# Turns of the identity on TensorE in idle stretches of the first and last graphs of a four-layer graph network

## The chip, the cores and the metric

The kernel runs on one core of a Trainium2 chip. The core has five engines with queues of their own: TensorE (PE; its weight loads are listed as PEld), VectorE (DVE), ScalarE (ACT), GpSimd (POOL) and SyncE (SP, which issues most transfers). The metric is the device time of one execution in microseconds, as the median of several runs. A profile is one execution of the program, with every instruction's start and duration.

## The reference

There are 32 graphs of 256 nodes with 256 features each. Every graph goes through four layers, and each layer adds its result to the running features:

```python
h = maximum(layernorm(x), 0); x = x + L0(h, adj)   # one head, softmax over a masked sum of two columns
h = maximum(layernorm(x), 0); x = x + L1(h, adj)   # eight heads: q k^T, masked softmax, times v, relu, times Wo
h = maximum(layernorm(x), 0); x = x + L2(adj, h)   # two attention layers: four heads, elu, then one head
h = maximum(layernorm(x), 0); x = x + L3(h, adj)   # one head, the features themselves as values
return x
```

All of it is 32-bit floating point.

## The kernel before

Each graph is cut into steps with short names. A step belongs to one engine: TensorE's steps are matrix products and transposes, VectorE's the masked scores and sums, ScalarE's the exponentials and copies out of PSUM, GpSimd's the normalising and the masks. Up to four graphs are in flight at a time, each in one of four slots of buffers.

The order is written out. `TIMES` gives each step a planned time within its graph, `START` the start of each graph, and `OWN` gives the first four and last four graphs planned times of their own. `turns(who)` sorts an engine's steps of all graphs by planned time, and that is the order in which the engine's queue is filled. Nothing is reordered at run time. A step that is not ready holds up all that stands behind it on its engine.

The PSUM is eight banks. The planner walks through TensorE's order and gives each step in `FILLS` one or two banks, and notes in `emptied` which earlier steps have to have read these banks. In TensorE's loop, `wait_for_bank(name, g)` waits for those readers first. Behind that come the step's own waits for its data, and then its matmuls. The last matmul of a step raises a semaphore for the readers.

TensorE's steps that the prediction names are, in the order of one graph:

- `hT0`, `hT1`, `hT2` (line 532): four transposes each of the normalised features of a layer; `mt` (line 526): the mask turned over, in bf16.
- `pj0` (line 506) the first layer's product with its weights, `rw0` (line 500) two transposes that spread a column, `ou0` (line 546) attention times values. Behind `ou0` stand the sum and the second layer's normalising on other engines, and then `hT1`.
- `tz0` to `tz3` (line 494): transposes of the second layer's weights of two heads each, once GpSimd has scaled them (line 423). ScalarE copies them out of the bank (line 713). VectorE's scores of the heads four to seven (line 858) wait for `tz0` and `tz1`.
- `xl0`, `xl1` (line 595) the third layer's product, `tz2_0`, `tz2_1` (line 494) its transposes, `s2_0`, `s2_1` (line 613) its sums, `pj3` (line 622).
- `rw3`, `rw4` (line 500), `tz2b`, `tz3b` (line 494), `ou3`, `ou4` (line 513): spread, transposes and sums of the last two attention steps. `z3` is VectorE's step that reads the bank of `rw3`.

In graph 0 the first steps of TensorE stand in this order: `hT0`, `mt`, `pj0`, `rw0`, `ou0`, and then graph 1's `hT0`.

Of the steps' banks, three matter here. The bank of `tz1` of graph 1 is that which ScalarE empties in copying `tz0` of graph 1. The bank of `tz2b` of graph 31 is that which `z3` of graph 31 reads. The bank of `tz0` of graph 0 is free once two of VectorE's score steps have read it.

A matmul of 32-bit operands is two MATMUL instructions in the trace (so a step of four products shows as eight), and a transpose is one.

Of the kernel before, what the change touches and what calls it, by code (L numbers as in the profile page):

```python
# [17 lines left out]
def four_graph_layers(nc, x, adj, w0, a0, wq, wk, wv, wo, w1, att_src1, att_dst1, b1, w2, att_src2,  # L18
# [4 lines left out]
    P = 128  # L23
# [16 lines left out]
    with ExitStack() as ctx:  # L40
        def sb(name, shape, dt=fp32):
            return ctx.enter_context(nc.sbuf_tensor(name, shape, dt))
# [12 lines left out]
        ident = sb("ident", [P, P])  # L55
# [55 lines left out]
        ps = ctx.enter_context(nc.psum_tensor("ps", [P, 8, 512], fp32))  # L111

        def halves(b):
# [133 lines left out]
        }  # L247

        ONE, TWO = 1, 2
# [22 lines left out]
        def turns(who):  # L272
            for _, g, _, name in sorted((planned(name, g), g, tau[name], name) for name, _ in TIMES[who] for g in range(G)):
                if g == 0 or name not in ONCE:
                    yield name, g
# [14 lines left out]
        for name, g in turns("PE"):  # L290
            now, mine = planned(name, g), []
            emptied[name, g] = []
            for n, taker in FILLS.get(name, ()):
                if n == TWO:
                    b = min((b for b in range(0, 8, 2) if b not in mine and b + 1 not in mine),
                            key=lambda b: max(free_at[b], free_at[b + 1]))
                else:
# [3 lines left out]
                    b = min((b for b in range(8) if b not in mine), key=rank)  # L301
# [18 lines left out]
        def bank(name, g, i=0):  # L320
            return banks[name, g][i]
# [159 lines left out]
        def _(engine):  # L481
            pe = Asks(engine)
            mm, tr = nc.tensor.matmul, nc.tensor.transpose
# [3 lines left out]
            def wait_for_bank(name, g):  # L487
                for taker, before in emptied[name, g]:
                    pe.wait_ge(steps_of[taker][before % len(SLOTS)], at[taker, before])
# [27 lines left out]
            for name, g in turns("PE"):  # L517
                s = g % len(SLOTS)
                wait_for_bank(name, g)
                b = bank(name, g) if name in FILLS else None  # L520
                if name == "mt":
                    pe.wait_ge(pool_steps[s], at["masks", g])
                    to = ps[:, b, :].bitcast(bf16)
# [50 lines left out]
                elif name in ("su0", "su1"):  # L574
                    f = int(name[-1])
                    b = bank("su0", g)
# [370 lines left out]
```

## Time and profile before

| what | value |
|---|---|
| median of 3 runs | 1365.28 us (1363.33 to 1366.87) |
| the profiled execution | 1365.02 us |
| its span, first to last instruction | 1363.3 us |
| TensorE busy | 1280.3 us, 94% |
| VectorE, ScalarE, GpSimd busy | 69%, 75%, 63% |
| mean granted clock of TensorE | 0.987 |

The span is split into 40 slices of 34 us on the page, with a digit for each engine's busy tenths and for TensorE's granted clock (9 is full). A timeline gives groups of like instructions with their start, the time from the first's start to the last's end, and in brackets the engine's idle time ahead and what ended it. The view of stretches gives each engine's busy time between two times, and the granted clock there. The chain of work that ended last is followed back from the last instruction.

### The profile page before, as it was taken

The numbers are of one execution on the slowest core, as the hardware profiler recorded it, in microseconds if no ns is written. First come the engines' busy times: TensorE is split into PE (matmuls) and PEld (weight loads), VectorE is DVE, ScalarE is ACT, GpSimd is POOL, SyncE is SP. The second block draws the span as 40 slices with busy tenths as digits, with TensorE's granted clock in tenths as the row PEclk, the third lists the DMA queues.
The fourth block names the chain that finished last, engine by engine and source line by source line (L and its number), as shares of the span: only waits on it lengthen the run. The fifth ranks groups of instructions, "written<-read, shape, count | busy, mean of one in ns | idle before, by whom it ended". The sixth has DMA issues, their size and how long they took to land.

```text
span 1363.3 us, 26382 instructions
## 1 busy us (share of the span) xinstructions
PE 1280.3 (94%) x8384; PEld 1038.9 (76%) x8384; DVE 936.2 (69%) x3896; ACT 1017.6 (75%) x2785; POOL 858.4 (63%) x1873
## 2 busy tenths in 40 slices
PE   4789999999999999999999999999999999999875
PEld 3577888788888878888787888878788887877654
DVE  3466767677777767777777777777777777667653
ACT  2578777778877777887777788777778877778741
POOL 4456666666666667676666767666676766676531
PEclk9999999999999999999999999999999999999977
DMA  6000000000000000000000000000000000000000
GB/s 196 1 1 1 25 24 2 24 25 25 24 25 24 1 25 24 25 24 25 22 3 24 25 25 25 24 22 4 25 24 25 24 25 16 9 24 9 1 0 31
DMA packets 30266, 30.92 MB, mean 23 GB/s; under 512 B 1968, under 2 KB 29744, under 8 KB 30128
## 3 DMA queue, kind: packets, MB, share of 16 engines
q1 hardware_dynamic: 28544, 27.53, 6.4%
q10 hardware_dynamic: 1584, 1.71, 0.6%
q8 instruction: 67, 1.10, 0.3%
q14 instruction: 71, 0.58, 0.2%
HBM read 20.84 MB, written 8.39 MB: 21 GB/s over the span
## 4 chain that ended last, share of the span: by engine, by line
PE 84%; ACT 9%; DVE 3%; issue 2%; POOL 2%; DMA 1%; SPq 0%; POOLq 0%; DVEq 0%
PE ps L494 14%; PE ps L506 11%; PE ps L595 9%; PE ps L622 8%; PE ps L554 8%; PE ps L613 8%; PE ps L513 7%; PE ps L583 5%; PE ps L567 4%; PE ps L546 4%; PE ps L500 3%; ACT z L719 2%; PE ps L532 2%; ACT z L649 2%; ACT hT L677 2%
## 5 line engine op out<-in xcount | busy, mean ns | idle before, releaser
L423 POOL TENSOR_SCALAR z<-z,rec 128x256 f32<-128x256 f32 x768 | 355.1, 485 | 130.4 <-DVE rec L869 99.2
L725 ACT ACTIVATE z<-z,neg_max 128x256 f32<-128x256 f32 x512 | 254.3, 502 | 15.5 <-DVE neg_max L858 14.0
L494 PE MATMUL ps<-ident,z 128*128 128x128 f32 x1792 | 240.4, 278 | 25.0 <-POOL z L423 12.3
L858 DVE CUSTOM_DVE_ANT_0 z<-ps,mask_n 128x256 f32<-128x256 f32 x512 | 186.2, 419 | 95.9 <-PE ps L567 90.5
L494 PEld LDWEIGHTS ps<-ident,z 128*128 128x128 f32 x1792 | 204.3, 143 | 60.4 <-POOL z L423 17.3
L793 DVE CUSTOM_DVE_ANT_0 z<-ps,mask_t 128x256 f32<-128x256 f32 x384 | 141.2, 417 | 23.7 <-PE ps L500 21.4
L649 ACT ACTIVATE z<-z,cols 128x256 f32<-128x256 f32 x320 | 137.6, 497 | 12.4 <-DVE neg_max L800 10.2
L713 ACT ACTIVATE pT<-ps 128x1024 f32<-128x1024 f32 x128 | 129.0, 1010 | 8.5 <-PE ps L494 7.3
L719 ACT ACTIVATE z<-z,neg_max 128x256 f32<-128x256 f32 x256 | 126.5, 496 | 1.1
L406 POOL TENSOR_SCALAR var_eps<-mean_var 128x2 f32<-128x2 f32 x128 | 24.8, 194 | 159.1 <-DVE mean_var L825 154.0
L613 PE MATMUL ps<-pT,val 128*128 128x256 f32 x512 | 122.3, 384 | 1.8 <-DVE pT L878 1.8
L595 PE MATMUL ps<-w_sb,hT 128*128 128x260 f32 x512 | 122.4, 393 | 0.6 <-ACT hT L677 0.6
L468 POOL TENSOR_SCALAR z<-z,neg_max 128x256 f32<-128x256 f32 x128 | 59.8, 485 | 98.7 <-ACT z L649 98.7
L622 PE MATMUL ps<-w_sb,pT 128*128 128x258 f32 x512 | 120.0, 386 | 0.2 <-DVE pT L897 0.2
L595 PEld LDWEIGHTS ps<-w_sb,hT 128*128 128x128 f32 x512 | 95.5, 192 | 25.0 <-issue 11.1
L622 PEld LDWEIGHTS ps<-w_sb,pT 128*128 128x128 f32 x512 | 94.5, 189 | 25.6 <-DVE pT L897 10.7
L613 PEld LDWEIGHTS ps<-pT,val 128*128 128x128 f32 x512 | 93.9, 193 | 13.0 <-DVE pT L878 2.0
L725 ACT ACTIVATION_READ_ACCUMULATOR z<-z,neg_max 128x1 f32 x512 | 99.0, 193 | 0.0
L409 POOL TENSOR_TENSOR rstd<-var_eps,minus_half 128x2 f32<-128x2 f32 x128 | 90.4, 706 | 10.7
L677 ACT ACTIVATE hT<-ps 128x512 f32<-128x512 f32 x96 | 56.5, 588 | 52.1 <-PE ps L532 52.1
L680 ACT ACTIVATE val<-ps 128x516 f32<-128x516 f32 x64 | 38.0, 594 | 75.4 <-PE ps L622 69.4
L878 DVE COPY pT<-ps 128x1024 f32<-128x1024 f32 x64 | 77.9, 1217 | 22.1 <-PE ps L494 21.8
(88 smaller groups left out, 2739.6 us busy)
## 6 DMA issues: line engine op xcount, KB each, us to landing
x_in<-in_x SPq DMA_DIRECT2D x32, 256.0 KB, 3.3
adj_in<-in_adj SPq DMA_DIRECT2D x32, 256.0 KB, 3.0
out<-x_run SPq DMA_DIRECT2D x32, 256.0 KB, 2.2
w_sb<-in_L_gnn_W SPq DMA_DIRECT2D x3, 256.0 KB, 7.6
w_sb<-in_L_gnn_W SPq DMA_DIRECT2D x1, 512.0 KB, 7.6
a_bc<-in_L_gnn_a ACTq DMA_DIRECT2D x2, 128.0 KB, 5.2
att_bc<-in_L_gnn_att_src ACTq DMA_DIRECT2D x1, 256.0 KB, 6.6
att_bc<-in_L_gnn_att_dst ACTq DMA_DIRECT2D x1, 256.0 KB, 8.2
```

Source lines behind the costliest of these rows:

```text
L423: made = op.tensor_scalar(z[s][:, h % 4, t, :], z[s][:, h % 4, t, :], factor(h, t), 0.0, ALU.mult, ALU.add)
L494: done = tr(halves(b)[:, m, t * P:(t + 1) * P], z[s][:, h % 4, t, m * P:(m + 1) * P], ident[:])
L506: done = mm(to(t), left[:, c, t * P:(t + 1) * P], w[:, c, 0:width], start=(c == 0), stop=(c == n_in - 1))
L595: done = mm(ps[:, b + half, 0:D + HEADS2], hT[s][:, c, t * P:(t + 1) * P], w1_sb[:, c, half, :], start=(c == 0), stop=(c == C - 1))
L613: done = mm(halves(b)[:, i, :], val2[s][:, m, h * F2:(h + 1) * F2], pT[s][:, h, m, :], start=(m == 0), stop=(m == T - 1))
L622: done = mm(ps[:, b + t, 0:D + 2], h1T[s][:, c // 2, c % 2, t * P:(t + 1) * P], w2_sb[:, c, :], start=(c == 0), stop=(c == CH - 1))
L649: made = fn(z[s][:, h, t, :], z[s][:, h, t, :], ACT.Prelu, bias=term(t, h), scale=-1.0, alpha=SLOPE)
L713: made = fn(rows(pT[s], 2 * i % 4, 2), both(f"tz{i}", g), ACT.Copy)
L719: made = fn(z[s][:, h, t, :], z[s][:, h, t, :], ACT.Exp, bias=neg_max[s][:, t, h:h + 1], accum_out=sum2[s][:, t, h:h + 1])
L725: made = fn(z[s][:, h % 4, t, :], z[s][:, h % 4, t, :], ACT.Exp, scale=-1.0, bias=neg_max1[s][:, h, t:t + 1], accum_out=sum1[s][:, h, t:t ...
L793: made = v.tensor_tensor_reduce(out=z[s][:, h, t, :], in0=row(h), in1=mask[:, t, :], scale=-1.0, scalar=HIGHEST, op0=ALU.add, op1=ALU.min, ...
L858: made = v.tensor_tensor_reduce(out=z[s][:, j, t, :], in0=halves(bank(f"S{f}", g, j))[:, t, :], in1=mask_n[s][:, t, :], scale=-1.0, scalar ...
```

## The change

In front of 21 steps of TensorE, behind the wait for the step's bank and ahead of the wait for its data, a number of transposes of the 128x128 identity is issued, from 4 to 50. Each writes the first 128 columns of the first bank that the step is going to fill, and nobody reads them. No semaphore is added and no order is changed. Twelve of the steps are in graphs 0 and 1 (171 transposes), nine in graphs 30 and 31 (141).

```diff
--- before.py
+++ after.py
@@ -246,6 +246,13 @@
                 1520.67, 1793.33),
         }
 
+        SPARE_TURNS = {
+            ("mt", 0): 50, ("pj0", 0): 4, ("rw0", 0): 4, ("ou0", 0): 30, ("hT1", 0): 14, ("k", 0): 4, ("S0", 0): 6,
+            ("S1", 0): 4, ("tz0", 0): 16, ("tz2", 0): 13, ("hT2", 0): 8, ("tz1", 1): 18,
+            ("s2_1", 30): 12, ("hT2", 31): 7, ("tz2_1", 31): 36, ("tz2_0", 31): 14, ("tz2b", 31): 22, ("ou3", 31): 4,
+            ("rw4", 31): 20, ("tz3b", 31): 22, ("ou4", 31): 4,
+        }
+
         ONE, TWO = 1, 2
         FILLS = {
             "mt": ((ONE, "mtE"),), "hT0": ((ONE, "hTE0"),), "hT1": ((ONE, "hTE1"),), "hT2": ((ONE, "hTE2"),),
@@ -518,6 +525,8 @@
                 s = g % len(SLOTS)
                 wait_for_bank(name, g)
                 b = bank(name, g) if name in FILLS else None
+                for _ in range(SPARE_TURNS.get((name, g), 0)):
+                    tr(ps[:, b, 0:P], ident[:], ident[:])
                 if name == "mt":
                     pe.wait_ge(pool_steps[s], at["masks", g])
                     to = ps[:, b, :].bitcast(bf16)
```

## Rows read from the trace of the kernel before

**Rows 1.** The page's 40 slices of the span, busy tenths of TensorE and its granted clock.

```profile
PE   4789999999999999999999999999999999999875
...
PEclk9999999999999999999999999999999999999977
```

**Rows 2.** TensorE's timeline, first 30 us: start, us, line, operation, [idle before, releaser].

```profile
9.40 1.09 PE L532 MATMUL ps<-ident,hn 128*128 128x128 f32 x4 [9.40 <-POOL hn L445]
...
12.61 3.78 PE L506 MATMUL ps<-w_sb,hT 128*128 128x258 f32 x8 [0.79 <-ACT hT L677]
17.08 0.69 PE L500 MATMUL ps<-ident,val 128*128 128x128 f32 x2 [0.69 <-ACT val L680]
22.54 3.75 PE L546 MATMUL ps<-val,z 128*128 128x256 f32 x8 [4.78 <-POOL val L457]
...
27.84 2.43 PE L506 MATMUL ps<-w_sb,hT 128*128 128x258 f32 x8 [0.26 <-ACT hT L677]
```

**Rows 3.** TensorE's timeline, 74 to 92 us.

```profile
74.54 1.91 PE L506 MATMUL ps<-w_sb,hT 128*128 128x258 f32 x8
...
81.93 1.09 PE L494 MATMUL ps<-ident,z 128*128 128x128 f32 x8 [2.73 <-ACT pT L713]
...
83.08 1.68 PE L494 MATMUL ps<-ident,z 128*128 128x128 f32 x8
84.90 1.93 PE L583 MATMUL ps<-pT,val 128*32 128x256 f32 x16
...
87.69 3.62 PE L613 MATMUL ps<-pT,val 128*128 128x256 f32 x16
```

**Rows 4.** Stretches: length, busy PE, PEld, DVE, ACT, POOL (instructions), clock, DMA.

```profile
45.80:49.20 3.40, 3.21 (x14) 2.87 (x15) 1.36 (x8) 1.57 (x3) 2.95 (x8) 0.50 0.02 5
49.20:52.60 3.40, 2.14 (x12) 1.58 (x10) 1.70 (x11) 3.40 (x15) 2.59 (x6) 1.00 0.01 2
...
45.80:49.20 3.40, 3.21 (x14) 0.50 0.02 5
```

**Rows 5.** Chain that ended last, first 140 us: start, us, engine, tile, line.

```profile
47.94 1.69 PE ps L494 x8
49.65 0.42 DVE z L858
...
91.31 1.75 PE ps L494 x16
```

**Rows 6.** GpSimd's timeline, 43 to 48 us.

```profile
45.94 1.85 POOL L423 TENSOR_SCALAR z<-z,rec 128x256 f32<-128x256 f32 x4 [0.18 <-DVE rec L869]
```

**Rows 7.** TensorE's timeline, last 65 us.

```profile
1301.56 5.43 PE L595 MATMUL ps<-w_sb,hT 128*128 128x260 f32 x16 [0.56 <-ACT hT L677]
...
1316.64 1.97 PE L494 MATMUL ps<-ident,z 128*128 128x128 f32 x8 [5.45 <-POOL z L423]
1320.71 1.94 PE L494 MATMUL ps<-ident,z 128*128 128x128 f32 x8 [2.10 <-POOL z L423]
1322.44 5.27 PE L613 MATMUL ps<-pT,val 128*128 128x256 f32 x16
...
1339.46 3.67 PE L513 MATMUL ps<-val,pT 128*128 128x259 f32 x8 [0.69 <-ACT pT L740]
...
1349.97 0.66 PE L500 MATMUL ps<-ident,cols 128*128 128x128 f32 x2 [2.92 <-DVE cols L919]
1353.87 1.11 PE L494 MATMUL ps<-ident,z 128*128 128x128 f32 x4 [3.25 <-POOL z L468]
1355.76 3.77 PE L513 MATMUL ps<-hn,pT 128*128 128x257 f32 x8 [0.78 <-ACT pT L740]
```

**Rows 8.** Chain that ended last, last 95 us.

```profile
1318.44 2.13 POOL z L423 x4
...
1335.87 0.17 DVE neg_max L800
...
1337.07 0.95 POOL z L468 x2
```

## Prediction

> **What bounds the kernel now.** I read the page's slices first. TensorE stands at nine tenths or more in all but the first three and the last two of 40 slices, and the granted clock is full in all but the last two [rows 1]. So between the ends nothing is to be had, and TensorE, which takes its stages in one fixed order, passes a delay on: time that it loses or wins in the first graphs shifts all that follows. The second view is TensorE's timeline of the first 30 us. I don't trust the clock column there, which shows 9: the work itself says otherwise. Eight matmuls of `pj0` take 3.78 us in graph 0 and 1.91 us at 74 us [rows 2, 3], so the first work runs at the lower of the two levels (1.2 against 2.4 GHz). The third reading is the tail: the same half-speed groups come back, each behind an idle stretch of 2 to 5 us [rows 7], and there one graph is left, so each lies on the chain that ends the run. The change puts turns of the identity into these idle stretches. What they give is the full clock; what they cost is TensorE's own time wherever the stage behind them was ready first.
>
> **Price of a turn.** The trace has no turn of the identity. The nearest rows are the kernel's own 128x128 fp32 transposes: 16 in 1.75 us at the full clock [rows 5], 0.11 us each; at half clock twice that, 0.22 us (4 in 1.09 us with the last one's tail [rows 2]). I use 0.11 and 0.22. Each turn is followed in the queue by its stage only; the change adds no wait and no DMA.
>
> **Part 1, fifty turns before `mt` of graph 0: a loss.** The long idle time of 9.40 us is ahead of `hT0`, the first stage in the order; the turns stand behind `hT0`, which ends at 10.49 [rows 2]. `pj0`, at 12.61, starts the only chain there is (`rw0`, scores, softmax, `ou0`, then graph 0's next layer), and now queues behind all fifty. How long they take depends on when the clock rises. Two rows bound that. Transposes that began with the window at 45.8 saw the full clock from 49.2, 3.4 us later [rows 4]. The other end is the start itself: `ou0` runs from 22.54 at the low level for its whole 3.75 us, and the rise falls into the group at 27.84 (2.43 us, between 3.78 and 1.91), about 6 us after 22.54 [rows 2]. With TensorE busy from 9.40 on, the rise comes at 12.8 to 15.6. Early: 10 turns at 0.22, 40 at 0.11, end at 17.2. Late: 23 and 27, end at 18.6. Taken between: 17.8; `mt` adds 0.4 and the four turns before `pj0` 0.44, so `pj0` starts near 18.6, 6.0 us late. It gets back 1.87 (3.78 to 1.91), about 0.3 in `rw0` (0.69, two transposes) and 1.85 in `ou0` (3.75 to 1.9) [rows 2, 3]: 4.0 us. The thirty turns before `ou0` (3.3 us at full clock) fit in its 4.78 us of idle time [rows 2]. Sum: **+2.0 us** (1.3 to 2.8).
>
> **Part 2, `tz0` of graph 0: a small gain.** Sixteen turns take 1.8 us and stand in an idle stretch that is longer. At 45.8 to 49.2 the clock was 0.50 [rows 4]; with TensorE kept at work I expect 1.00. `tz0` then ends 0.9 earlier, but `tz1` cannot start before GpSimd has scaled its heads at 47.79 [rows 6], so it still starts at 47.94 and ends 0.6 earlier (1.69 to 1.09 [rows 3, 5]). VectorE's next scores wait for that end (49.65 [rows 5]). **-0.6 us** (0 to -0.9).
>
> **Part 3, eighteen turns before `tz1` of graph 1: a loss.** What ends the 2.73 us of idle time ahead of it is ScalarE's copy out of the bank [rows 3]: the bank wait itself. The turns are written behind that wait, in that bank, so they begin when `tz1` could begin, and don't fill the idle time at all: 18 x 0.11 = **+2.0 us**. The fall that follows in the trace (1.68 us for eight transposes against 1.09, and 1.93 for sixteen matmuls that take about 1.07 at full clock [rows 3]) stays as likely as before, as the idle time ahead is the same. The far ends: no fall any more, 2.0 - 1.45 = +0.5; a fall that catches the turns themselves, up to 18 x 0.22 = +4.0.
>
> The other turns of the first graph (4 to 14) take less than the idle time in which they stand, and cost nothing while the clock is full; the same for those of graphs 30 and 31 not named below. If later waits of the first graphs take up some of the shift, I allow 0 to 1 us; I take 0.
>
> **Part 4, the tail: the gain.** Each group against its full-clock likeness [rows 3, 7]:
> - seven turns before `hT2` of graph 31: `xl1` and `xl0`, 5.43 us, become about 3.7 (16 such matmuls in 3.62 [rows 3]): -1.7.
> - 36 turns (3.9 us) in the 5.45 us before `tz2_1` cost nothing and don't matter for `tz2_1`, since the chain goes by GpSimd's scaling at 1318.44 [rows 8]. With 14 turns (1.5 in 2.10) they keep the clock for `tz2_0`, 1.94 to 1.09: -0.85; and `s2_1`, `s2_0`, 5.27 to 3.62: -1.65.
> - 22 turns before `tz2b` come after its bank wait, which is the end of `z3` (1335.87 plus 0.17 [rows 8]); at 0.11 they end at 1338.45, while the data are there at 1338.02 [rows 8]: +0.4.
> - `ou3`, 3.67 to 1.91: -1.75. `rw4`, 0.66 to about 0.40: -0.25, its 20 turns (2.2) within 2.92. `tz3b`, 1.11 to about 0.6: -0.5, its 22 turns (2.4) within 3.25. `ou4`, 3.77 to 1.91: -1.85.
>
> Sum: **-8.2 us** (-9 if the turns before `tz2b` are hidden, -6.5 if one of the stretches falls all the same).
>
> **Total.** +2.0 - 0.6 + 2.0 - 8.2 = -4.8 us. The profiled execution took 1365.02 us (span 1363.3 and 1.7 around it), so 1360.2 us. The median of the runs shown is 1365.28, 0.3 above that, so the profiled one is typical.
>
> **Rivals.**
> 1. *The first graphs' delay is taken up.* If TensorE were not the bound between 87 and 1280 us, the +3.4 of the start would vanish in later waits: 1365.0 - 8.2 = 1356.8. For it: a slice marked nine tenths may leave some tenths of a microsecond idle in each graph. Against: such waits are mostly round trips from TensorE through ScalarE and back, which shift along, and the slices show no stretch in which TensorE rests [rows 1]. 0.15.
> 2. *Slower: turns neither raise nor hold the clock.* The place is the fifty turns: all at 0.22 they take 11 us, `pj0` starts at 10.5 + 11 + 0.6 + 0.9 = 23.0, 10.4 late, and `ou0` comes another 2 late behind thirty turns of 6.6 us; `tz1` pays 4.0; in the tail 36, 14, 22, 20 and 22 turns at 0.22 run over their idle time by 2.5, 1.0, 2.7, 1.5 and 1.6. Sum +25.7, 1390.7 us. It decides as soon as the clock stays low through the fifty, since the same failure takes the tail's 8.2 away. Against it: from 45.8 to 49.2 TensorE ran transposes of `z` alone, 3.21 of 3.40 us, and behind them the clock went from 0.50 to 1.00 [rows 4]. What stays open is that the identity is mostly zeros and `z` is not. 0.06.
> The Trainium skill, page "TensorE: Matmul & The Clock Gate", section "Part 4: PE-mode transpose", has this rival's rule: the full clock doesn't engage for transposes, which don't count as busy in the same way. By it the sum would be the 1390.7 of this rival. The trace speaks against it in that one stretch.
> 3. *The start costs more.* A late rise (+2.8), no gain at `tz0`, and a fall within `tz1`'s turns (+4.0): +6.8 - 8.2 = -1.4, 1363.6 us. 0.17.
> 4. *The change does little of what it says*: the idle left beside the turns is still enough for half of the tail's falls: +3.4 - 4.1, 1364.3 us. 0.05.
> My forecast keeps 0.57, with 1358 to 1362.4 as its own range.
>
> **How the numbers follow.** A measurement of this kernel can tell about 0.3%, 4.1 us, from no change; faster means below 1361.2. Three quarters of the forecast's chance lie below that (0.43) and all of rival 1: 0.58. The rest of the forecast with rivals 3 and 4: 0.36 the same. Rival 2: 0.06 slower. The range 1356.5 to 1364.0 holds the forecast, most of rivals 1 and 3, and so some 8 in 10.
>
> **What would show it.** In the changed profile: `pj0` of graph 0 starting near 18.6 and lasting 1.9 (part 1); `tz0` of graph 0 at 1.1 and `tz1` of graph 1 about 2 us behind ScalarE's copy (parts 2, 3); all tail groups at their full-clock times, with no clock below 1.00 in the last 70 us (part 4); stages in mid-run about 3.4 us later than now. If `pj0` still lasts 3.8, rival 2 holds; if mid-run stages stand where they stood, rival 1. The prediction is wrong if the fifty turns end far from 17.8 or the shift at 100 us isn't that at 1250.

## The result and the profile after

The changed kernel takes 1361.07 us (median of 13 runs, 1358.53 to 1361.85), the kernel before 1364.25 us (13 runs, 1362.66 to 1366.87). The medians lie 3.2 us apart, against a forecast of 4.8 us. The ratio on record is 0.9974, a gain of 0.26%, with a 95% interval of 0.9966 to 0.9983 (the two medians alone give 0.9977). The profiled execution took 1359.31 us, among the three shortest of the thirteen.

The page's slices of the changed kernel:

```profile
span 1357.6 us, 26997 instructions
...
PE   6889999999999999999999999999999999999987
...
PEclk9999999999999999999999999999999999999999
```

What counts here are the clock digits: 9 to the end, where there were two 7s [rows 1], and TensorE's last two slices at 8 and 7 tenths where they were 7 and 5. TensorE is busier (96%, of a shorter span) because it turns the identity over, not because it has more to do for the result.

TensorE's timeline in the first 30 us, to be laid beside [rows 2] (line 529 is the turns):

```profile
10.05 1.08 PE L541 MATMUL ps<-ident,hn 128*128 128x128 f32 x4 [10.05 <-POOL hn L452]
10.93 6.85 PE L529 MATMUL ps<-ident 128*128 128x128 f32 x50
17.62 0.39 PE L535 MATMUL ps<-ident,mask_n 128*128 128x128 bf16 x4
...
18.28 1.91 PE L513 MATMUL ps<-w_sb,hT 128*128 128x258 f32 x8
...
21.15 3.44 PE L529 MATMUL ps<-ident 128*128 128x128 f32 x30
26.10 1.97 PE L555 MATMUL ps<-val,z 128*128 128x256 f32 x8 [1.51 <-POOL val L464]
```

`pj0` starts at 18.28 where it started at 12.61, and lasts 1.91 in place of 3.78; `ou0` starts at 26.10 in place of 22.54 and lasts 1.97 in place of 3.75. So `ou0` ends 1.8 us later than before. In this execution 0.65 us of that is not the turns': `hT0` itself, which waits for GpSimd, came at 10.05 in place of 9.40.

The same view around `tz1` of graph 1, beside [rows 3]:

```profile
79.91 0.38 PE L507 MATMUL ps<-ident,val 128*128 128x128 f32 x2
83.03 2.18 PE L529 MATMUL ps<-ident 128*128 128x128 f32 x18 [2.73 <-ACT pT L722]
85.05 1.04 PE L501 MATMUL ps<-ident,z 128*128 128x128 f32 x8
...
86.14 1.04 PE L501 MATMUL ps<-ident,z 128*128 128x128 f32 x8
87.29 1.07 PE L592 MATMUL ps<-pT,val 128*32 128x256 f32 x16
```

The idle time of 2.73 us is still there in full, ended by the same copy of ScalarE, and the eighteen turns take 2.18 us behind it. No fall of the clock follows in this execution (1.04 and 1.07 where it was 1.68 and 1.93).

The tail, beside [rows 7]:

```profile
1303.85 3.75 PE L604 MATMUL ps<-w_sb,hT 128*128 128x260 f32 x16 [0.56 <-ACT hT L686]
...
1311.62 4.09 PE L529 MATMUL ps<-ident 128*128 128x128 f32 x36
...
1321.38 1.09 PE L501 MATMUL ps<-ident,z 128*128 128x128 f32 x8 [1.51 <-POOL z L430]
1322.31 3.62 PE L622 MATMUL ps<-pT,val 128*128 128x256 f32 x16
...
1334.30 2.62 PE L529 MATMUL ps<-ident 128*128 128x128 f32 x22 [1.26 <-DVE neg_max L809]
1336.76 0.60 PE L501 MATMUL ps<-ident,z 128*128 128x128 f32 x4
...
1338.05 2.02 PE L520 MATMUL ps<-val,pT 128*128 128x259 f32 x8 [0.25 <-ACT pT L749]
...
1346.80 0.43 PE L507 MATMUL ps<-ident,cols 128*128 128x128 f32 x2 [0.65 <-DVE cols L928]
...
1351.82 2.00 PE L520 MATMUL ps<-hn,pT 128*128 128x257 f32 x8 [0.25 <-ACT pT L749]
```

Every group runs at the full clock, and all turns but those before `tz2b` end ahead of their stage's data: idle time is left in the brackets. The 22 turns at 1334.30 start where VectorE has read the bank, and `tz2b` follows them with no idle time at all.

How the delay of the start travels, from one row of each of the two kernels, the same transposes of graph 30 (before, then after):

```profile
1280.99 1.06 PE L494 MATMUL ps<-ident,z 128*128 128x128 f32 x8 [0.67 <-POOL z L423]
```

```profile
1283.25 1.06 PE L501 MATMUL ps<-ident,z 128*128 128x128 f32 x8 [0.67 <-POOL z L430]
```

They stand 2.26 us later than before. The same shift is 2.23 at 92 us, and it is 2.24 in a group of sums (line 613 before) that starts at 208.97 in place of 206.73: nothing in the 1200 us between takes it up.

### The profile page after: what moved, and what is told of

Read it like the earlier page. It is cut to its first block, busy times and chain, and to the rows that moved or that the text cites. A ratio compares the mean times of both kernels' runs of the same rounds, so it can differ in the third digit from the quotient of the medians.

```text
span 1357.6 us, 26997 instructions
## 1 busy us (share of the span) xinstructions
PE 1298.3 (96%) x8696; PEld 1062.6 (78%) x8696; DVE 935.8 (69%) x3896; ACT 1017.8 (75%) x2785; POOL 858.5 (63%) x1873
## 4 chain that ended last, share of the span: by engine, by line
PE 83%; ACT 9%; DVE 3%; issue 2%; POOL 2%; DMA 1%; SPq 0%; POOLq 0%; DVEq 0%
PE ps L501 14%; PE ps L513 11%; PE ps L604 9%; PE ps L631 8%; PE ps L563 8%; PE ps L622 8%; PE ps L520 6%; PE ps L592 5%; PE ps L576 5%; PE ps L555 4%; PE ps L507 3%; ACT z L728 2%; PE ps L541 2%; ACT z L658 2%; ACT hT L686 2%
## 5 line engine op out<-in xcount | busy, mean ns | idle before, releaser
L734 ACT ACTIVATE z<-z,neg_max 128x256 f32<-128x256 f32 x512 | 254.1, 501 | 15.5 <-DVE neg_max L867 14.0
L501 PE MATMUL ps<-ident,z 128*128 128x128 f32 x1792 | 236.1, 275 | 9.6 <-POOL z L430 8.0
L501 PEld LDWEIGHTS ps<-ident,z 128*128 128x128 f32 x1792 | 200.8, 141 | 43.3 <-POOL z L430 16.1
```

What stands on the lines that cost most here:

```text
L501: done = tr(halves(b)[:, m, t * P:(t + 1) * P], z[s][:, h % 4, t, m * P:(m + 1) * P], ident[:])
L734: made = fn(z[s][:, h % 4, t, :], z[s][:, h % 4, t, :], ACT.Exp, scale=-1.0, bias=neg_max1[s][:, h, t:t + 1], accum_out=sum1[s][:, h, t:t ...
```

## The experiments

My theory was that the turns in the tail give some 8 us, that those at the start cost some 3 and don't get lost on the way, and that a turn is free only where it stands ahead of the wait that ends the idle time. Where two versions are compared, I compare their ratios to the kernel before, which ran on the same chip with each.

**Only the tail.**

```diff
         SPARE_TURNS = {
-            ("mt", 0): 50, ("pj0", 0): 4, ("rw0", 0): 4, ...
-            ("S1", 0): 4, ..., ("tz1", 1): 18,
             ("s2_1", 30): 12, ("hT2", 31): 7, ...
```

> Only the nine steps of graphs 30 and 31 keep their turns; graphs 0 and 1 run as before. My account (start costs some 3 us, tail gives 8): mid-run stages stand where they stood before the change (shift 0 at 190 us), the tail gives 8 us, so 1356.3 us against the 1364.25 of before, and faster than the full change (1361.07) by some 5. Rival, the start's turns cost nothing or gain: at best as fast as the full change, 1361 or above.

Measured: 1357.11 us, ratio 0.9953 (0.9940 to 0.9965); the kernel before took 1363.45 beside it. So the nine tail steps alone give 6.3 us, and the twelve steps of the first graphs cost 2.9 (0.9974 against 0.9953). Mid-run stages stand within 0.3 us of the first profile of before (the group of sums starts at 207.02 against 206.73). The rival, a start that costs nothing, falls. But the gain is 6.3, not 8.

**Without the turns before `tz1`.**

```diff
-            ("S1", 0): 4, ("tz0", 0): 16, ("tz2", 0): 13, ("hT2", 0): 8, ("tz1", 1): 18,
+            ("S1", 0): 4, ("tz0", 0): 16, ("tz2", 0): 13, ("hT2", 0): 8,
```

> The full change without the eighteen turns before tz1 of graph 1. My account: these turns begin when the bank is free and cost their own 2.0 us, so 1359.1 us against 1361.07, with tz1 of graph 1 starting at the end of ScalarE's copy. Rival: they hold the clock over the idle stretch and so pay for themselves (the fall costs 1.5 when it comes), then 1361 to 1362.5, with the granted clock below 1.00 behind tz1 more often than in the full change.

Measured: 1358.37 us, ratio 0.9958 (0.9945 to 0.9970): 2.2 us better than the full change, about what the eighteen turns by themselves would cost, though the two intervals still touch (0.9966 to 0.9970). In its profile `tz1` starts at 82.02, at the end of ScalarE's copy and behind the same 2.73 us of idle time, and no fall follows. The rival, turns that pay for themselves, has nothing for it.

**Without the fifty before `mt`.**

```diff
-            ("mt", 0): 50, ("pj0", 0): 4, ("rw0", 0): 4, ("ou0", 0): 30, ...
+            ("pj0", 0): 4, ("rw0", 0): 4, ("ou0", 0): 30, ...
```

> The full change without the fifty turns before mt of graph 0. My account: pj0 of graph 0 is back at about 12.6 us and lasts 3.8 again, the thirty turns before ou0 still raise the clock, ou0 ends about 1 us earlier than before the change and so some 3 us earlier than with the fifty; 1358.2 us against 1361.07. Rival: the early clock is worth what the fifty turns cost, then 1361 or above; if ou0's turns don't raise the clock either, ou0 comes 2 late and lasts 3.75, and the time is 1363 or more.

Measured: 1356.93 us, ratio 0.9947 (0.9933 to 0.9960), 3.7 us better than the full change. TensorE's timeline of this version, the start and then `tz1` of graph 1:

```profile
12.91 3.77 PE L513 MATMUL ps<-w_sb,hT 128*128 128x258 f32 x8
...
17.64 3.44 PE L529 MATMUL ps<-ident 128*128 128x128 f32 x30
22.59 1.97 PE L555 MATMUL ps<-val,z 128*128 128x256 f32 x8 [1.51 <-POOL val L464]
```

```profile
76.39 0.38 PE L507 MATMUL ps<-ident,val 128*128 128x128 f32 x2
79.51 4.10 PE L529 MATMUL ps<-ident 128*128 128x128 f32 x18 [2.73 <-ACT pT L722]
83.40 1.92 PE L501 MATMUL ps<-ident,z 128*128 128x128 f32 x8
```

`pj0` is slow again (3.77), but thirty turns in 3.44 us show the full clock in the time before `ou0`, and `ou0` is at full clock and not late (22.59 against 22.54 [rows 2]). The fifty bought the speed of `pj0` and `rw0`, which is less than they cost; the full clock for `ou0` comes from the thirty as well. The rival falls. The second fence holds the far end of part 3: the eighteen turns took 4.10 us, 0.22 each, at the low level, and `tz1` 1.92. Against the first profile of before, `rw0` of graph 2 starts 2.4 us earlier and `tz1` 1.5 later: 3.9 us lost in between.

**42 turns before `hT0` in place of the fifty before `mt`.**

```diff
-            ("mt", 0): 50, ("pj0", 0): 4, ("rw0", 0): 4, ("ou0", 0): 30, ...
+            ("hT0", 0): 42, ("pj0", 0): 4, ("rw0", 0): 4, ("ou0", 0): 30, ...
```

> The full change, with 42 turns before hT0 of graph 0 (ahead of which TensorE is idle for 9.4 us) in place of the fifty before mt. My account: the turns run from about 2 to 8.4 or 9.8 us, the clock rises on transposes of the identity alone, and pj0, rw0 and ou0 run at full clock without a delay: ou0 ends 4.5 us earlier than before the change, 6.5 earlier than with the fifty; 1354.6 us against 1361.07. Rival, the first graph's chain is not what the later ones wait for: mid-run stages don't move with it, and the time stays near 1361. Rival, turns of the identity alone don't raise the clock: pj0 still lasts 3.8, hT0 starts near 11.4, 1363 or more.

Measured: 1354.90 us, ratio 0.9934 (0.9922 to 0.9946), 5.5 us better than the full change. Its timeline, and then two stretches of the turns (length, busy PE, PEld, DVE, ACT, POOL with counts, clock, DMA):

```profile
2.20 6.42 PE L529 MATMUL ps<-ident 128*128 128x128 f32 x42 [2.20 <-POOL hn L399]
9.23 0.66 PE L541 MATMUL ps<-ident,hn 128*128 128x128 f32 x4 [0.62 <-POOL hn L452]
...
12.01 1.98 PE L513 MATMUL ps<-w_sb,hT 128*128 128x258 f32 x8
...
19.90 1.97 PE L555 MATMUL ps<-val,z 128*128 128x256 f32 x8 [1.51 <-POOL val L464]
...
77.84 3.53 PE L529 MATMUL ps<-ident 128*128 128x128 f32 x18 [2.73 <-ACT pT L722]
```

```profile
2.20:5.55 3.35, 3.35 (x16) 3.35 (x17) 0.17 (x1) 0.00 (x0) 0.00 (x0) 1.00 0.84 221
5.55:8.60 3.05, 3.05 (x28) 2.83 (x26) 0.80 (x4) 0.00 (x0) 1.81 (x5) 1.00 1.01 326
```

Sixteen turns fall into the first 3.35 us, 0.21 each, and 28 into the next 3.05, 0.11 each (turns overlap, so the two counts come to more than 42): the clock rose at 5.5 us with nothing but turned identities behind it. Behind that `pj0` takes 1.98 and none of the first steps is late: `ou0` ends 4.4 us earlier than before the change. The clock column reads 1.00 in both stretches, although the counts say otherwise for the first: before the first recorded change it can't be trusted. Both rivals fall: `pj0` is fast, and the eighteen turns of `tz1`, mid-run, start 5.2 us earlier than in the first profile of the full change (77.84 against 83.03). They took 3.53 us, so here too the fall caught them.

**The eighteen turns ahead of the bank wait.**

```diff
-            ("S1", 0): 4, ("tz0", 0): 16, ("tz2", 0): 13, ("hT2", 0): 8, ("tz1", 1): 18,
+            ("S1", 0): 4, ("tz0", 0): 16, ("tz2", 0): 13, ("hT2", 0): 8,
...
+        EARLY_TURNS = {("tz1", 1): 18}
+        BESIDE = {("tz1", 1): ("rw0", 2)}
...
+                for _ in range(EARLY_TURNS.get((name, g), 0)):
+                    tr(ps[:, bank(*BESIDE[name, g]), 3 * P:4 * P], ident[:], ident[:])
                 wait_for_bank(name, g)
```

> The full change, but the eighteen turns of tz1 of graph 1 are issued ahead of the wait for its bank, into columns that nobody reads of the bank of rw0 of graph 2. My account: now they fill the 2.73 us that ScalarE's copy leaves idle (2.0 of them), tz1 starts at the end of that copy as without turns, and no fall follows: 2 to 4 us faster than the full change, 1357.5 to 1358.5 us, and never a granted clock below 1.00 behind tz1. Rival, the place in the queue does not matter and the price is that of the turns themselves: 1361.

Measured: 1357.30 us, ratio 0.9954 (0.9940 to 0.9968), 2.7 us better than the full change, with intervals that just touch. TensorE at that place:

```profile
79.16 0.38 PE L510 MATMUL ps<-ident,val 128*128 128x128 f32 x2
79.38 2.13 PE L530 MATMUL ps<-ident 128*128 128x128 f32 x18
82.28 1.09 PE L504 MATMUL ps<-ident,z 128*128 128x128 f32 x8 [0.77 <-ACT pT L727]
```

The turns fill 2.1 us of the idle stretch, 0.77 us of it is left, and `tz1` starts when the copy ends. All five executions have a mean clock of 1.000, which leaves no room for a fall (one of 3.4 us makes it 0.999, as in the second profile of the full change below). With the turns behind the wait only three of thirteen had it. So it is the place in the queue that costs, and the rival falls.

**All turns where nothing waits for TensorE.**

```diff
-            ("mt", 0): 50, ...
-            ..., ("tz1", 1): 18,
-            ..., ("tz2b", 31): 22, ("ou3", 31): 4,
+            ("hT0", 0): 42, ...
+            ..., ("ou3", 31): 4,
...
+        EARLY_TURNS = {("tz1", 1): 18, ("tz2b", 31): 24}
+        BESIDE = {("tz1", 1): ("rw0", 2), ("tz2b", 31): ("ou3", 31)}
```

> Turns only where nothing waits for TensorE: 42 before hT0 of graph 0 and none before mt, the eighteen of tz1 of graph 1 and 24 of tz2b of graph 31 ahead of their bank waits and in other banks, the rest as in the full change. My account: start -4.5 and -0.6, no price at tz1 and no fall there, tail -6.3 to -8 and 0.4 less than with the turns behind the wait: 1351 us, some 10 below the full change and 4 below the version with 42 turns before hT0 alone. Rival, later waits of the first graphs take up what the start gives: 1355.

Measured: 1351.91 us, ratio 0.9912 (0.9898 to 0.9925), the fastest version here: 8.5 us below the full change and 3.0 (0.9934 to 0.9912) below the version with 42 turns before `hT0` alone. Mid-run stages stand 5.6 us earlier than in the first profile of before, which is what the start had won. The rival, later waits that take up the gain, falls in this direction too. The place before `tz2b` in this version:

```profile
1324.98 2.78 PE L530 MATMUL ps<-ident 128*128 128x128 f32 x24
1328.48 0.63 PE L504 MATMUL ps<-ident,z 128*128 128x128 f32 x4 [0.71 <-POOL z L478]
...
1329.79 2.01 PE L523 MATMUL ps<-val,pT 128*128 128x259 f32 x8 [0.25 <-ACT pT L754]
```

The turns of `tz2b` leave 0.71 us idle in front of it.

**The kernel before, a second profile.**

> The kernel before once more, for a second profile. The tail alone gave 6.3 us in the medians where I had summed 8.2 from the one profile. Theory: the profile of before was one in which xl1 of graph 31 caught a fall of the clock (3.49 us against 2.0), and most executions have no fall there: then xl1 and xl0 of graph 31 take 2.0 and 1.9 here, and the time is near 1363.4. Rival: all tail groups are as in the first profile and the missing 1.9 us lies elsewhere.

Measured: 1363.67 us. The transposes of graph 30 shown further up, `xl1` and `xl0` of graph 31 and `ou4`, and then `tz1` of graph 0 and `ou0` of graph 1:

```profile
1281.68 1.07 PE L494 MATMUL ps<-ident,z 128*128 128x128 f32 x8 [0.68 <-POOL z L423]
...
1302.26 3.75 PE L595 MATMUL ps<-w_sb,hT 128*128 128x260 f32 x16 [0.56 <-ACT hT L677]
...
1354.40 3.77 PE L513 MATMUL ps<-hn,pT 128*128 128x257 f32 x8 [0.78 <-ACT pT L740]
```

```profile
48.83 1.94 PE L494 MATMUL ps<-ident,z 128*128 128x128 f32 x8 [0.96 <-DVE neg_max L858]
50.56 3.62 PE L546 MATMUL ps<-val,z 128*128 128x256 f32 x8
```

Sixteen matmuls in 3.75 us where the first profile had 5.43 [rows 7]: no fall there, with no turns in the kernel. The tail groups behind it are about as slow as in the first profile (`tz2_0` 1.94 again, `s2_1` and `s2_0` 5.03 against 5.27, `ou3` 3.55 against 3.67, `ou4` 3.77 again). From the start of these transposes of graph 30 to the end of `ou4` the first profile of before takes 78.54 us, this one 76.49 and the full change 70.57. So the tail is worth 5.9 us against this execution and 8.0 against the first, and 1.7 of the 2.05 between them is that one fall. That most executions lack it, as the theory has it, isn't shown by one more profile; the 6.3 us between the medians fits it. At 48 us, on the other hand, this execution has more of the low clock than the first: `tz1` takes 1.94 and `ou0` 3.62.

**The full change, a second profile.**

> The full change once more, for a second profile. Ten of its thirteen executions showed a mean clock of 0.999 or less and 1360.6 us or more, the profiled one 1.000 and 1359.3. Theory: in those the clock falls in the idle stretch before tz1 of graph 1, and that takes 1.7 us more of TensorE's time there. Rival: the slower ones differ at the start, by the moment of the first rise.

Measured: 1361.81 us. The start and `tz1` of graph 1, and the clock there:

```profile
9.67 1.09 PE L541 MATMUL ps<-ident,hn 128*128 128x128 f32 x4 [9.67 <-POOL hn L452]
10.55 8.06 PE L529 MATMUL ps<-ident 128*128 128x128 f32 x50
...
19.11 1.91 PE L513 MATMUL ps<-w_sb,hT 128*128 128x258 f32 x8
```

```profile
83.85 3.80 PE L529 MATMUL ps<-ident 128*128 128x128 f32 x18 [2.73 <-ACT pT L722]
87.49 1.04 PE L501 MATMUL ps<-ident,z 128*128 128x128 f32 x8
```

```profile
80.00:83.80 3.80, 1.12 (x10) 0.88 (x9) 2.18 (x13) 3.80 (x12) 3.80 (x6) 1.00 0.00 0
83.80:87.20 3.40, 3.35 (x16) 3.35 (x17) 0.00 (x0) 1.97 (x8) 0.77 (x2) 0.50 0.02 5
```

Theory and rival each hold a part. The fifty turns took 8.06 us in place of 6.85, so `pj0` came at 19.11, 0.8 later than in the first profile; and the clock stood at 0.50 from 83.8, so that the eighteen turns took 3.80 us in place of 2.18. Mid-run stages are 4.7 us later than in the first profile of before, 2.4 more than in the first of after.

## Why the prediction was right, and where it was not

**The whole.** Predicted 1360.2, measured 1361.07, inside the range and inside the forecast's own. That the time came within 0.9 us is in part luck: the gain was 3.2 of the 4.8 that I summed, and the profiled execution that I subtracted it from was 0.8 above the median. As for the chances, 0.26% lies within the 0.3% to which I had given 0.36, not beyond it, where I had put 0.58, though the interval reaches past it. The tail gives 6.3 and the start takes 2.9 (by the ratios), where I had 8.2 and 3.4.

**Part 1** held in sign and mechanism, and the two profiles straddle its size: +2.0 forecast (1.3 to 2.8). `ou0` ended 1.1 later by the turns in the first profile, just under the range, and 2.3 later in the second (2.6 less the 0.27 by which `hT0` was late). The moment of the rise makes the difference. In the first it lies at about 13.4, with 16 turns and transposes in the 3.4 us before it and 44 in the 4.4 us after it, by the rows below; in the second at about 15.5 (12 in the 2.1 us before it, 31 in the 3.1 us after). I had bounded it by 12.8 and 15.6. What the fifty cost against leaving them out was more than I expected, 3.7 us against 2.9: without them `ou0` ended 1.7 us earlier than before the change, where I had put 1.

```profile
10.00:13.40 3.40, 3.35 (x16) 3.38 (x17) 2.70 (x12) 1.88 (x2) 2.28 (x4) 1.00 0.95 256
13.40:17.80 4.40, 4.40 (x44) 4.39 (x43) 0.00 (x0) 0.00 (x0) 0.83 (x2) 1.00 0.93 222
```

**Part 2** held in the first pair of profiles: the shift goes from 1.8 at `ou0` to 1.1 at `tz2`, 0.7 against 0.6. In the second pair it goes from 2.2 to 0.8, so 1.4, as that execution of before ran slower there; a forecast from one profile could not show that.

**Part 3** held in sign, place and median: 2.2 us by the version without these turns, against 2.0. Single executions spread over the bounds that I gave: 1.1 in the first pair (before with a fall, after without), 2.75 in the second profile of after, 3.9 where the fall caught all of the turns. So the median is that of a mixture, and that it comes out near the bare price of the turns may be luck. Ten of the thirteen executions of the full change had a mean clock below 1.000 and took 1360.6 us or more; the three others took 1359.3 or less. Whether a fall came is plain only in the profiles. With the turns behind the wait three of four have one that catches them (4.10, 3.53 and 3.80 us in place of 2.18); without them one of four has a fall behind `tz1` (the first of before). So the turns behind the wait don't keep the fall away; ahead of the wait they did, in all nine executions of the two versions that have them there (mean clock 1.000). Without the eighteen turns four of five executions show less than 1.000, but that doesn't tell where: the profiled one shows 0.999, and its clock is 1.00 at `tz1` and falls only in the last 2 us, when TensorE is done.

The sentence on the other turns of the first graph, which were to cost nothing, misses one stage. `S1` of graph 0 also waits for its bank: its four turns start at 44.10, when VectorE has read it, and `S1` 0.56 us later. It cost nothing further on: GpSimd's scaling for `tz0` stands 1.8 us later than before, which is the delay that `ou0` already had, and VectorE's scores from `S1` start behind `tz0`, at 48.72.

**Part 4** named the mechanism and mis-sized the sum. In the profiled pair the tail gives 8.0 (from 2.26 late to 5.71 early at the end of `ou4`), as summed, and the 0.4 that the turns before `tz2b` take away is there (the shift goes from -1.79 to -1.39). But the median gain of the tail is 6.3. The step that failed is the first item, -1.7 for `xl1` and `xl0` of graph 31, and with it the sentence that the profiled execution is typical: 1365.02 is 0.8 above the median of the 13 runs, and in the second profile of before the two take 3.75 us without any turns, so that the item is worth nothing there. The rows of the first profile gave a hint. I had written that each half-speed group stands behind an idle stretch of 2 to 5 us; this one has 0.56 us ahead of it [rows 7], and the second profile has the same 0.56 and no fall. 6.5 was the least that I gave for this sum; 6.3 is just below it, though its own interval (0.9940 to 0.9965, 4.8 to 8.2 us) takes in both. (With the turns before `tz2b` hidden the sum comes to -8.6, not to the -9 that I gave.)

**The rivals.** The first falls by the shift of 2.26 that is still whole at 1283 us. The second falls too: the clock rose during the fifty turns in both profiles, and in the version with 42 turns before any other work it rose on turns alone, 28 in 3.05 us at 0.11 each behind sixteen at 0.21. The Trainium skill, page "TensorE: Matmul & The Clock Gate", section "Part 4: PE-mode transpose", says that the full clock doesn't engage for transposes. That rule does not hold for the transposes of this kernel, by the same two figures. The third was right about how: the second profile of the full change has both the late rise and the fall within the turns of `tz1`. Its price was less, as `tz0` gained all the same. The fourth has nothing for it, since no tail group fell in either profile of the full change.

## What to carry to other kernels

In this kernel, work that is there only to keep the clock up was free only where it ended ahead of the wait that ends the idle time. Look up which wait that is: where it is the bank's, turns written behind it fill nothing, lengthen the chain, and can themselves be slowed by the fall that they were to prevent, as in three of four profiles here. Put the same turns in front of the first stage rather than behind it, and take the expected gain of a clock effect from several executions, since a fall of the clock in one profile may be absent from the next.

## What I had not expected of the hardware

The moments at which the clock changes differ between executions of one program. In the two profiles of the full change the fifty turns took 6.85 and 8.06 us with the same start to within 0.4 us. In the two of before, one has a slow `xl1` and the other has not, and around 48 us one has 3.4 us at the low level and the other 6.8. A fall can also come when the work has started again: in the first profile of before `tz1` of graph 1 starts at 81.93, TensorE is busy for 1.37 of the 1.40 us from 81.9 to 83.3 with the clock at 1.00, and from 83.3 to 86.7 the clock is at 0.50 with TensorE busy for 3.27 of 3.40 us. In the second profile of the full change it comes just as the work starts (at 83.8, the turns at 83.85). A turn of the identity costs what a transpose of data costs, 0.11 us at the full clock and 0.21 at half.
